# Order of the bases' rows and split of the columns in a sort of graph edges

## The edit

The third row of bases (`base_up`) is made and sent ahead of the first pair of weights' copies in ScalarE's order, and the row `base_lo` of chunk 0 is sent by SyncE, behind `base_hi`, in place of ScalarE. `count(2)` stands ahead of the first two low products in TensorE's order. The letters of the columns change: four chunks have 28 D, 34 A and 4 V (27, 35 and 4 before), the last has 20 D, 32 A and 14 V (24, 30 and 12 before).

```diff
-KINDS = ["AADADADADAVDADAADADADADAADADADVADAD" + "AADADADADAVDADAADAAADAADADADVADAD"] * (NCHUNK - 1) + ["DAADVADADAV" * 6]
+KINDS = ["AADADADADAVDADAADADADADAADADADVADAD" * 2] * (NCHUNK - 1) + ["DAADVADADAV" * 2 + "DAADVADAVAV" * 2 + "DAADVADAAAV" * 2]
...
                     counts_by_bucket(0)
                     counts_by_bucket(1)
-                    sp.wait_ge(base_rows, 1)
-                    sp.dma_start(hot[EROWS:EROWS + 1], base_hi[:, 0:CHUNK]).then_inc(rows_in, 16)
+                    rows_of_bases(0)
                     sp.wait_ge(rows_in, 32)
                     sp.wait_ge(upper_in, 16)
                     load_x(1)
...
                     turn_w(0, range(KC))
                     turn_w(1, range(KC))
+                    pe.wait_ge(count_out, 2)
+                    count(2)
                     low_w(0)
                     low_w(1)
                     turn_w(2, range(KC))
                     turn_w(3, range(KC))
                     pe.wait_ge(slot_bases, 1)
                     pe.matmul(base_col_ps, tile_base[0:1, :], ones[0:1, 0:1], start=True, stop=True).then_inc(base_col, 1)
-                    pe.wait_ge(count_out, 2)
-                    count(2)
                     for g in range(NPICK):
                         prefix(0, g)
...
                     copy_counts(0)
                     copy_counts(1)
-                    turned_weights(0)
                     act.wait_ge(mix_bases, 1)
                     act.activation(base_up[:], mix_at[:].to_broadcast([NBKT, CHUNK]), ACT.Copy,
                                    bias=-float(MID_TILE) * UPPER, scale=UPPER).then_inc(upper_row, 1)
                     act.wait_ge(upper_row, 1)
                     act.dma_start(hot[EROWS + 2:EROWS + 3], base_up[:]).then_inc(upper_in, 16)
-                    act.wait_ge(base_rows, 2)
-                    act.dma_start(hot[EROWS + 1:EROWS + 2], base_lo[:, 0:CHUNK]).then_inc(rows_in, 16)
+                    turned_weights(0)
                     copy_counts(2)
                     turned_weights(1)
```

More of the change, by code:

```diff
@@ L70 @@
 HCOLS = 11
-KINDS = ["AADADADADAVDADAADADADAADADADVADAD" + "AADADADADAVDADAADAAADAADADADVADAD"] * (NCHUNK - 1) + ["DAADVADADAV" * 6]
+KINDS = ["AADADADADAVDADAADADADAADADADVADAD" * 2] * (NCHUNK - 1) + ["DAADVADADAV" * 2 + "DAADVADAVAV" * 2 + "DAADVADAAAV" * 2]
 PE_COLS = [(k, c) for k in range(NCHUNK) for c in range(CHUNK) if KINDS[k][c] != "D"]
```

## The program it belongs to

```python
edge_index = jnp.stack([src, dst])
edge_index_t = jnp.stack([src, dst], axis=1)
h = jnp.maximum(_layernorm(x, axis=-1), 0.0)
x = x + _L0_gnn_ref(h, edge_index_t, 1250, L0_gnn_W, L0_gnn_b)
#   L0: relu(concat(h[src], h[dst]) @ W.T + b), summed over the edges by src
h = jnp.maximum(_layernorm(x, axis=-1), 0.0)
x = x + _L1_gnn_ref(h, edge_index, edge_weight, 1250, L1_gnn_W, L1_gnn_alpha)
#   L1: (h @ W.T)[src] * edge_weight, summed by dst; then where(out >= 0, out, alpha * out)
```

## The kernel as it stood

| | before |
|---|---|
| median of three runs | 999.74 us (999.52 to 1002.29) |
| profiled execution, its own time | 1000.17 us |
| span of its profile | 998.5 us |
| TensorE busy | 959.6 us (96%) |
| VectorE busy | 875.2 us (88%) |
| ScalarE busy | 764.1 us (77%) |
| GpSimd busy | 654.2 us (66%) |
| sort: first column's one-hot on VectorE | 44.12 us |
| sort: load of the table issued | 255.01 us |

### One profiled run, no edit

The page is one execution under the profiler, slowest core; times in us unless marked ns, Lnnn a source line. Parts: engine busy times, 40 slices in busy tenths (PEclk is TensorE's granted clock), DMA queues, the critical chain, the costliest instruction groups (busy, mean ns, idle before and its releaser), DMA issues.

```text
span 998.5 us, 20342 instructions
## 1 busy us (share of the span) xinstructions
PE 959.6 (96%) x4761; PEld 779.9 (78%) x4762; DVE 875.2 (88%) x1778; ACT 764.1 (77%) x1633; POOL 654.2 (66%) x942
## 2 busy tenths in 40 slices
PE   5899999999899999999999999999999999999997
PEld 5678887887688888888878887888888788777876
DVE  7799999998499999999999999999999788874444
ACT  4579998998488888888888888888888766764110
POOL 4688888888667777777777777777777755530000
PEclk9889999999999999999999999999999999999999
DMA  4300000000111111111111111111111100010011
GB/s 143 87 4 4 3 3 3 3 2 2 52 46 42 41 43 43 43 41 42 43 41 43 41 41 41 41 41 42 43 43 37 32 32 31 21 44 1 21 42 42
DMA packets 35732, 35.16 MB, mean 35 GB/s; under 512 B 7650, under 2 KB 31967, under 8 KB 35684
## 3 DMA queue, kind: packets, MB, share of 16 engines
q1 hardware_dynamic: 30284, 31.44, 10.2%
q0 software_dynamic: 4368, 0.68, 1.7%
q10 hardware_dynamic: 1032, 2.45, 0.7%
HBM read 30.92 MB, written 3.28 MB: 34 GB/s over the span
## 4 chain that ended last, share of the span: by engine, by line
PE 69%; DVE 2%; ACT 1%; DMA 1%; issue 1%; POOL 0%; POOLq 0%; ACTq 0%
PE node_ps L1223 8%; PE edge_ps L1262 8%; PE node_ps L1224 8%; PE edge_ps L1267 8%; PE edge_ps L1263 8%; PE edge_ps L1268 8%; PE m_ps L1234 4%; PE psum L1375 3%; PE psum L1377 3%; PE psum L1376 3%; PE m_ps L1357 1%; PE edge_ps L1335 1%; PE edge_ps L1336 1%; PE edge_ps L1327 1%; PE edge_ps L1331 1%; PE edge_ps L1332 1%
## 5 line engine op out<-in xcount | busy, mean ns | idle before, releaser
L1464 ACT ACTIVATE msg_hi<-edge_ps 128x512 fp32r<-128x512 f32 x332 | 198.0, 596 | 57.7 <-PE edge_ps L1268 57.7
L1179 POOL TENSOR_TENSOR M<-M,pair_w 125x125 f32 x332 | 161.2, 486 | 123.2 <-DVE pair_w L1611 93.4
L1625 DVE SCALAR_TENSOR_TENSOR msg_lo<-edge_ps,msg_hi 128x512 fp32r<-128x512 f32 x332 | 224.1, 684 | 15.9 <-ACT msg_hi L1464 11.0
L445 POOL DMA_INDIRECT edge_table<-fields,row_no x132 | 168.6, 1277 | 47.2 <-issue 47.2
L912 ACT ACTIVATE lane_piece<-hot_lane,fields 125x128 fp32r<-125x128 bf16 x510 | 158.0, 393 | 6.1 <-DVE hot_lane L548 6.1
L756 PE MATMUL psum<-hot_tile,lane_piece 125*128 125x384 f32 x594 | 147.4, 371 | 7.2 <-ACT lane_piece L912 5.5
L1163 POOL TENSOR_TENSOR hot_w<-hot_d,weight_l 128x252 fp32r<-128x252 bf16 x166 | 141.8, 854 | 0.0
L1223 PE MATMUL node_ps<-msg_hi,hot_s 128*125 128x512 f32 x332 | 134.6, 405 | 0.3 <-DVE msg_lo L1625 0.3
L1262 PE MATMUL edge_ps<-b_hi,turned_d 125*128 x332 | 131.9, 397 | 1.2 <-ACT turned_s L1448 0.9
L1267 PE MATMUL edge_ps<-a_hi,turned_s 125*128 x332 | 131.3, 395 | 0.6 <-ACT turned_s L1448 0.6
L1263 PE MATMUL edge_ps<-b_lo,turned_d 125*128 x332 | 130.9, 394 | 0.0
(11 more groups left out here) (264 smaller groups left out, 2049.0 us busy)
## 6 DMA issues: line engine op xcount, KB each, us to landing
spread<-edge_rows SPq DMA_DIRECT2D x190, 125.0 KB
out_dram<-result SPq DMA_DIRECT2D x10, 224.0 KB
edge_table<-fields,row_no POOLq DMA_INDIRECT x132, 2.6
w_in<-in_L_gnn_W_dram ACTq DMA_DIRECT2D x1, 2048.0 KB, 12.4
S<-in_x_dram SPq DMA_DIRECT2D x1, 1792.0 KB
w_in<-in_L_gnn_W_dram SPq DMA_DIRECT2D x1, 1024.0 KB, 5.6
S<-in_x_dram SPq DMA_DIRECT2D x1, 448.0 KB
edge_table<-zeros POOLq DMA_DIRECT2D x1, 384.0 KB, 9.3
```

Source lines behind the costliest of these rows:

```text
L445: pool.indirect_dma_start(table_dram[:, :], bass.IndirectOffsetOnAxis(ap=row_no[:, c:c + 1], axis=0), fields[:, c, 0:TABLE_FIELDS], None). ...
L1179: pool.tensor_tensor(part, part, pair_w[h][:, j, 0, 0:BN], ALU.add).then_inc(m_added, 1)
L1464: act.activation(msg_hi[j][:], edge_ps[j][:], ACT.Relu).then_inc(hi_ready, 1)
L1625: dve.scalar_tensor_tensor(out=msg_lo[j][:], in0=edge_ps[j][:], scalar=0.0, in1=msg_hi[j][:].bitcast(F32), op0=ALU.max, op1=ALU.subtract). ...
```

## On the chip

The edit hardly moved the run time (-0.16%).

| | before | after |
|---|---|---|
| median | 999.94 us (997.99 to 1002.30, 20 runs) | 998.80 us (995.93 to 1001.71, 20 runs) |
| profiled execution, its own time | 1000.17 us | 999.74 us |
| span of its profile | 998.5 us | 998.0 us |
| first row transfer | 45.00 us | 44.66 us |
| load of the table issued | 255.01 us | 253.59 us |

The ratio after to before is 0.9984, 95% interval [0.9977, 0.9991]: some 1.6 us less, and clear of noise; the two medians themselves differ by 1.1 us.

What follows compares the result with a forecast made beforehand. The prediction took GpSimd's 132 row transfers to bound the sort stage. An earlier first prefix product (0.3 us) and count 2's copy out of the way (about 0.7) gave 1.0 us: 998.7 us, between 997.4 and 1000.1.

Steps and rivals of the forecast that it cites:

- The end of the sort hangs on the chain of 132 transfers: Sort stage: GpSimd's 132 row transfers, never starved between chunks, set its end; the new column split gives about 0 us.
- The first prefix product moves from 27.7 to 27.4 us: TensorE, early sort: with count 2 earlier and the rows there by 25.3 us, this product starts 0.3 us sooner.
- If the turns of the weights' parts 2 and 3 run at half pace: TensorE, early sort, strongest counter-case: low clock adds 1.8 us to these turns, sort starts about 0.8 us later, kernel 1000.5 us.
- ScalarE's copy of count 2 leaves the way of the second prefix product: ScalarE, early sort: this 0.75 us copy no longer delays the next weights the second prefix needs, gaining about 0.7 us.
- In all 1.0 us: Start of the sort's row transfers: total gain of 1.0 us, passed on by picks, slots and transfers.

## Review

### Why the prediction was right

**The main cause.** The kernel is 0.16% faster (0.9984 [0.9977, 0.9991], and 0.9980 [0.9969, 0.9991] when measured again) because the sort's row transfers start earlier, and they start earlier by the new order of work ahead of them: 25.64 us after TensorE's first turns (the products that transpose the weights) in the mean of three profiles with the new order, 26.43 us in the mean of three with the old one. What gives way are the waits of VectorE among its first nine picks (the copies by which it takes the results of TensorE's prefix products): 1.8 to 2.3 us with the old order, none with the new.

How much of the gain is the order's is not settled by the times. With the new order alone the ratio was 0.9988 [0.9977, 1.0000]; with the new split of columns alone it was 0.9996 [0.9985, 1.0006]. By the medians of the same runs, the order alone was 0.4 us below the kernel before, the split alone level with it, and both together 1.8 us below. So the order as the larger part is what the runs favour and the profiles bear out; that the split gives nothing once the order is in is not shown.

**Both halves of the order are needed.** The order has two halves: count 2 (TensorE's third pass of counts per column) ahead of the low products, and the rows of bases ahead of ScalarE's copies. With count 2 moved alone the ratio was 0.9999 [0.9986, 1.0011]. The waits among the nine picks shrank to 0.56 us, but the first prefix product waited 1.85 us for a row of bases that ScalarE had sent only at 26.01 us, behind its copies. With the rows moved alone the ratio was 1.0013 [1.0001, 1.0024]. The row was early, but the waits among the picks stayed, 2.04 us of them, with 1.48 us before the second pick, behind the copy of count 2. Neither half alone gained; that the rows alone are slower, and not level, no profile explains.

**Point by point.**
- *The end of the sort hangs on the chain of 132 transfers, which never starves, so their number and their start count, and the split gives about nothing.* Right. After the change the chain still has 0.30 us between transfers; over eight profiles it took 208.3 to 210.4 us from first transfer to table load, with no clear difference by the letters, while its start moved from 42.39 to 45.00 us. This spread of the chain's own length, 2.1 us, is larger than the gain, and the forecast left it out.
- *The first prefix product moves from 27.7 to 27.4 us.* Right only where TensorE's turns run at full pace: 27.24 in one profile of the changed kernel, 29.41 in the other, where sixteen turns took 3.78 us in place of 2.05.
- *If the turns of the weights' parts 2 and 3 run at half pace, the sort starts 0.8 us later and the kernel takes 1000.5 us.* This step failed. The slow turns came, and the first transfer was issued at 44.66 us, still 0.34 us before the 45.00 of the kernel before. The first pick came 2.0 us later (30.09 against 28.12), but the picks then ran nine in a row in 5.79 us, while before VectorE had waited 2.3 us among its first nine. Part of those waits was the kernel before's own stretch at 0.50 of the full clock, from 30.0 to 33.4 us. So the forecast charged the new order a low stretch and left out the one that the old order pays a little later, which was there in all five profiles without the whole new order. Whether the new order keeps that stretch away, or three profiles without it are chance, was not tested.
- *ScalarE's copy of count 2 leaves the way of the second prefix product, some 0.7 us.* Right as a mechanism: the wait before the second pick was 0.61 and 1.28 us in two profiles of the kernel before, it stays with the rows moved alone, and it is gone with count 2 moved alone. It was too small as the whole price of the waits, since the waits behind it go too, 1.8 to 2.3 us in all.
- *In all 1.0 us.* Of the right size for the median, and that is in part luck. The ratio says 1.6 us, and with the order alone 1.2 us; the start of the transfers, counted from the first turns, moved by 0.8 us in the mean of three profiles each. But that mean stands for no single case: against the 26.43 us of the old order, the one profile with turns of 2.05 us gained 2.3 us and the two with turns of 3.8 us nothing. The forecast had plus 1.0 and minus 0.8 us for these two cases, and was too low in both.

**What each execution adds on its own.** Besides the stretch amid the picks, TensorE runs slow in three places in some runs and not in others: at the turns of parts 2 and 3, behind the load of the table, and near 887 us. Each moves a single profile by up to 1 or 2 us. The windows view (busy us and count of each engine, granted clock, DMA share, GB/s) of the kernel after, of the turns alone in the first row, for PE and PEld only, and of all work in the others:

```profile
25.20:29.10 3.90, 3.78 (x16) 3.48 (x16) 1.00 0.73 199
...
880.00:887.00 7.00, 5.13 (x28) 3.78 (x26) 6.24 (x16) 3.39 (x7) 4.23 (x8) 1.00 0.47 151
887.00:891.00 4.00, 3.60 (x19) 3.49 (x19) 2.59 (x7) 1.56 (x4) 0.46 (x1) 0.57 0.00 0
```

Where the clock falls near 887 us, behind a stretch in which TensorE was busy 5.13 of 7 us, the rest of the span took 221.0 to 221.1 us instead of 219.9. The kernel before was busy 5.39 of those 7 us, and there the clock stayed. The fall costs 1.1 us, and it hit the changed kernel's profile and not that of the kernel before, which is why those two spans differ by only 0.5 us when the table's load was 1.4 us earlier. Five of the eight profiles have such a fall there: both of the changed kernel, those of the new order alone and of the new split alone (where it lasts twice as long, and the rest takes 222.0 us), and that of count 2 moved alone. Whether the change plays a part in it is open. The clock can also fall where TensorE has waited for the table. In the profile of the new order alone the timeline and the windows show it:

```profile
257.69 3.63 PE L887 MATMUL psum<-w0T_hi,minus_ident 128*128 128x512 f32 x10 [1.82 <-DMA raw<-edge_table]
```

```profile
259.00:266.00 7.00, 6.20 (x24) 5.00 (x23) 3.65 (x8) 1.99 (x4) 4.24 (x6) 0.52 0.11 32
```

TensorE idles 1.82 us for the table, then runs at 0.52 of full speed, and the loop's first node sum comes 12.7 us after VectorE's first use of the table, where 11.5 is the rule: 1.2 us lost. The kernel before had such a wait (1.84 us) and such a stretch too, without that loss, and with count 2 moved alone there was a wait of 1.78 us and no such stretch. The changed kernel's profiles had waits of 0 and 0.91 us and no such stretch; with the new split alone there was a wait of 0.99 us and a stretch. So neither the wait nor the split decides it.

### What to carry to other kernels

When a step waits for two things that end within half a microsecond of each other, moving one of them gives nothing; find both from the rows and move both, then test each half alone. Where one engine's unbroken chain sets a stage's end, look for gains at its start and not in how the other engines share their load. And take several profiles before one pair is explained: here two profiles of the same code differed by 2.3 us at the first transfer, more than the change was worth.

### What the runs showed of the hardware

The granted clock of the windows view can't be relied on early in a profile. The view reads 1.00 for the turns at 25.20 to 29.10 us in the profile after, which took 3.78 us, and the same sixteen took 2.05 us in the second profile of the same code, also at 1.00:

```profile
25.00:27.00 2.00, 2.00 (x16) 1.85 (x16) 1.00 0.38 47
```

Later, four turns took 1.06 us where the view reads 0.50 (kernel before, 31.15 us) and 0.61 us where it reads 1.00 (kernel after, 31.90 us). The turns of 3.78 us early on are 1.84 times as long as those of 2.05 us; by their durations they look like work at the lower of the two levels, 1.2 and not 2.4 GHz. The clock's own entries in these two traces fit that: the first entry is the high level, from 30.5 us on in the profile with the slow turns and from 22.9 us on in the other, and for the time ahead of it the view shows 1.00 without an entry. The load of x, which runs beside them in both profiles of the changed kernel (issued at 25.08 and 25.12 us), can't be the reason, since in one of them the turns are fast. The Trainium skill, "TensorE: Matmul & The Clock Gate", section "Seeing it yourself", warns that the clock events in a Trainium2 trace have been seen to be unreliable and should be cross-checked; the durations here agree with that warning.
